# A four-stage transformer kernel: int8 products behind the second weighted sum, and the last but one projection between the last scores

### What is the reference?

```python
x = x + xattn0(ln(x), ctx, itok)   # 16 heads of 32; a token sees 4 neighbouring keys of 128, chosen by itok
x = x + int8_ffn(ln(x), rhs)       # scales by row and by column, round to +-127, product, scale back
x = x + xattn1(ln(x), ctx, ctx)    # 16 heads of 32 over all 128 keys, with biases
x = x + switch_ffn(ln(x))          # top-1 of 8 experts, 256 slots each, 512 -> 2048 relu -> 512

# switch_ffn(x): a token that finds no slot keeps its own value
logits = x @ w_switch + b_switch
routes = softmax(logits).argmax(-1)
pos = position of the token among those of its expert
keep = pos < capacity
y = relu(buf[slot] @ w1 + b1) @ w2 + b2
out = where(keep, y_flat[slot], x) * (pmax / pmax)
```

### Which lines change?

In the loop: int8 products 3 and 4 (j = 2, 3) follow the second weighted sum; the two int8 transposes use two different banks, so the first waits for the context copies of the group behind it and not for its residual; the last two product banks are swapped. ScalarE takes the high parts of the context behind the logits. The high and low parts of the second layer's output weight are made later in iteration 9, the reciprocal of the int8 column scales (iteration 1) later too. The 16 loads that zero the slot table, all of iteration 4, ahead of its inverse rows, go by fours to the ends of iterations 2 to 5. Behind the loop: projection of group 14 between the last scores and weighted sums of group 15; inverse of group 15, scaling, plain rows, scatter, choice and placing take other places in their queues.

```diff
-            return st_bank[0] if s >= LAST - 1 and j % 2 else o_bank
+            return st_bank[0] if (s, j) in ((LAST - 1, 2), (LAST, 1), (LAST, 3)) else o_bank
...
-        f_bank = (st_bank[0], st_bank[1], o_bank, q_bank)
+        z_bank = (pv_bank, o_bank)
+        f_bank = (st_bank[0], st_bank[1], q_bank, o_bank)
...
# SyncE, loop
-                if i == 4:
-                    sp.wait_ge(zrow_done, 1)
-                    for n in range(E * RT):
-                        load(slot_tiles[n, :, :], zrow[:, :], slot_zero)
...
+                if 2 <= i < 6:
+                    sp.wait_ge(zrow_done, 1)
+                    for n in range(NSUB * (i - 2), NSUB * (i - 1)):
+                        load(slot_tiles[n, :, :], zrow[:, :], slot_zero)
...
# GpSimd, behind the loop
-            scatter_rows(LAST - 2)
             tail_root(LAST - 1, 0)
             bias_xb(LAST, 0)
             bias_xb(LAST, 1)
             tail_root(LAST - 1, 1)
+            scatter_rows(LAST - 2)
...
# ScalarE, loop
                     if i == 0:
+                        k_high(1, 0)
                         wo_high(0)
-                    if i == NSUP + 1:
-                        wo_high(1)
...
-                    if fr and not route_tail:
+                    if fr:
                         q_high(F, 1)
+                    if route_tail:
+                        logits_bias(TT)
                     if int8_tail:
                         z_copy(TT, 1)
+                    if i == NSUP + 1:
+                        wo_high(1)
                     if oo:
                         for m in range(KC):
                             c_high(O, m)
-                    if fr and route_tail:
-                        q_high(F, 1)
-                    if route_tail:
-                        logits_bias(TT)
...
# ScalarE, behind the loop
             c_copy(LAST, 1)
+            for m in range(KC):
+                c_high(LAST - 1, m)
             exps(LAST, 2)
             logits_bias(LAST - 2)
             c_copy(LAST, 2)
             exps(LAST, 3)
-            for m in range(KC):
-                c_high(LAST - 1, m)
...
# VectorE, loop
+            def rhs_inverse():
                 step(v.reciprocal(xn[:, 1, :], rscale[:, :]))
...
-                    if i == NSUP + 1:
-                        wo_low(1)
...
                         q_low(F, 1)
                         row_max(F, 0)
+                    if i == NSUP + 1:
+                        wo_low(1)
+                    if i == 1:
+                        rhs_inverse()
...
# VectorE, behind the loop
-            inverse(LAST, 0)
-            inverse(LAST, 1)
             residual(LAST - 1, 0)
             choose(LAST - 2)
             residual(LAST - 1, 1)
-            place_tokens(LAST - 2)
             tail_stat(LAST - 1, 0)
+            inverse(LAST, 0)
+            inverse(LAST, 1)
             residual(LAST - 1, 2)
             tail_shift(LAST - 1, 0)
+            place_tokens(LAST - 2)
+            residual(LAST - 1, 3)
+            tail_stat(LAST - 1, 1)
+            tail_shift(LAST - 1, 1)
+            for m in range(KC):
+                c_scale(LAST, m)
+            for m in range(KC):
+                c_low(LAST, m)
             for j in range(NSUB):
                 plain(LAST - 2, j)
-            residual(LAST - 1, 3)
-            tail_stat(LAST - 1, 1)
-            for m in range(KC):
-                c_scale(LAST, m)
-            tail_shift(LAST - 1, 1)
-            for m in range(KC):
-                c_low(LAST, m)
             residual(LAST, 0)
-            choose(LAST - 1)
             residual(LAST, 1)
             tail_stat(LAST, 0)
+            choose(LAST - 1)
             residual(LAST, 2)
             tail_shift(LAST, 0)
             residual(LAST, 3)
             tail_stat(LAST, 1)
+            tail_shift(LAST, 1)
             place_tokens(LAST - 1)
-            tail_shift(LAST, 1)
...
# TensorE
                 if m == 2 and 0 <= s - 3 < NSUP:
-                    pe.wait_ge(f_deq, NSUB * (s - 2))
+                    pe.wait_ge(f_deq, NSUB * (s - 2) - 1)
...
             def int8_transpose(s, h):
                 pe.wait_ge(f_z, NSUB * s + 2 * h + 2)
                 if h == 0:
+                    pe.wait_ge(craw_done, KC * (s + 2))
+                else:
                     pe.wait_ge(res_done, NSUB * (s + 1))
-                else:
-                    pe.wait_ge(f_T_evac, 2 * s + 1)
-                bank = o_bank[:, :].bitcast(bf16)
+                bank = z_bank[h][:, :].bitcast(bf16)
...
+                    if mid:
+                        weighted(i, 1)
                     if int8_tail:
                         int8_product(TT, 2)
                         int8_product(TT, 3)
                     if mid:
-                        weighted(i, 1)
 
                         scores(i, 2)
...
             route_logits(LAST - 2)
+            project_out(LAST - 1, 0)
             weighted(LAST, 2)
             scores(LAST, 3)
             logits_back(LAST - 2)
+            project_out(LAST - 1, 1)
             weighted(LAST, 3)
-            project_out(LAST - 1, 0)
-            project_out(LAST - 1, 1)
+            project_out(LAST - 1, 2)
             route_counts(LAST - 2)
-            project_out(LAST - 1, 2)
             project_out(LAST - 1, 3)
```

More of the change, by code:

```diff
@@ L454, in _ @@
                         bias_rows(O + 1, j)
+                if 2 <= i < 6:
+                    sp.wait_ge(zrow_done, 1)
+                    for n in range(NSUB * (i - 2), NSUB * (i - 1)):
+                        load(slot_tiles[n, :, :], zrow[:, :], slot_zero)
             inverse_rows(LAST - 1)
             bias_rows(LAST - 1, NSUB - 1)
-            inverse_rows(LAST)
             bias_rows(LAST, 0)
             bias_rows(LAST, 1)
+            inverse_rows(LAST)
+            bias_rows(LAST, 2)
+            bias_rows(LAST, 3)
             for j in range(NSUB):
                 plain_rows(LAST - 2, j)
-            bias_rows(LAST, 2)
-            bias_rows(LAST, 3)
             sp.wait_ge(q_done, KC * NS)
@@ L779, in z_copy @@
                 wait(act, f_acc, NSUB * s + 2 * h)
-                a.activation(zT[:, :, :, :].rearrange("p a k t -> p (a k t)"), o_bank[:, :].bitcast(bf16),
+                a.activation(zT[:, :, :, :].rearrange("p a k t -> p (a k t)"), z_bank[h][:, :].bitcast(bf16),
                              ACT.Copy).then_inc(f_T_evac, 1)
@@ L855, in _ @@
                     if i == 0:
-                        k_high(1, 0)
                         k_high(1, 1)
@@ L1196, in residual @@
                         dve.wait_ge(x2_store[j], 16 * NSUP)
+                    if s == LAST:
+                        dve.wait_ge(r_plain, NSUB * (LAST - 1 - NSUP))
                 v.tensor_tensor(xs_of(s)[:, j, 0:D], out_bank(s, j)[:, :], xb[:, j, :], ALU.add).then_inc(res_done, 1)
@@ L1665, in weighted @@
                     wait(pe, inv_done, 2 * s)
+                    if 0 <= s - 2 < NSUP:
+                        pe.wait_ge(f_T_evac, 2 * (s - 2) + 1)
                 elif m == 1 and NSUP <= s - 2 < LAST - 2:
@@ L1690, in project_out @@
                         pe.wait_ge(rt_evac, NSUB * (s - NSUP))
-                wait(pe, res_done, NSUB * s + j - (s >= LAST - 1 and j > 0))
+                if s == LAST or (s, j) == (LAST - 1, 3):
+                    pe.wait_ge(res_done, NSUB * s + j - (j > 0))
+                else:
+                    wait(pe, res_done, NSUB * s + j)
                 c_hi, c_lo = c_of(s)[1:]
@@ L1717, in int8_product @@
                     pe.wait_ge(exp_done, HPC * KC * (s + 2) + j + 1)
-                elif j == 3:
+                elif j == 2:
                     pe.wait_ge(q_lo_done, KC * (s + 3) + 2)
```

### What did one profiled run look like?

The page is one execution under the profiler, slowest core; times in us unless marked ns, Lnnn a source line. Parts: engine busy times, 40 slices in busy tenths (PEclk is TensorE's granted clock), DMA queues, the critical chain, the costliest instruction groups (busy, mean ns, idle before and its releaser), DMA issues.

```text
span 1323.5 us, 21134 instructions
## 1 busy us (share of the span) xinstructions
PE 1174.9 (89%) x7688; PEld 854.1 (65%) x7704; DVE 905.9 (68%) x1548; ACT 693.2 (52%) x1053; POOL 310.0 (23%) x330
## 2 busy tenths in 40 slices
PE   6887999969999999799899999755499999999996
PEld 4553656536565566466566666344499999999995
DVE  6457887767777877868788877475466666665662
ACT  3443466554655756655645554522354655566461
POOL 6221141414421211412222222132201201110110
PEclk9999899989999999999999999877699999999999
DMA  8113134171330541332342332264657458547710
GB/s 277 61 35 102 28 111 123 61 233 60 102 105 33 153 113 33 105 89 90 88 140 83 90 101 73 50 202 164 210 175 250 158 211 309 192 156 270 275 55 17
DMA packets 84852, 171.49 MB, mean 130 GB/s; under 512 B 9219, under 2 KB 9859, under 8 KB 82720
## 3 DMA queue, kind: packets, MB, share of 16 engines
q1 hardware_dynamic: 80928, 162.20, 38.4%
q0 software_dynamic: 3840, 8.18, 1.7%
HBM read 140.64 MB, written 34.18 MB: 132 GB/s over the span
## 4 chain that ended last, share of the span: by engine, by line
PE 57%; DVE 24%; issue 7%; ACT 4%; DMA 3%; POOL 2%; SPq 1%; DVEq 0%; ACTq 0%; POOLq 0%
PE bank L296 14%; PE bank L298 14%; PE bank L297 14%; DVE negm L1112 7%; PE bank L1646 3%; DVE inv L1168 2%; PE bank L1674 2%; PE bank L1678 2%; DVE c_full L1176 2%; DVE xs L1197 2%; PE bank L1721 2%; SPq L324 1%; PE bank L1603 1%; DMA c_full<-inv_scratch 1%; DVE amax L1217 1%
## 5 line engine op out<-in xcount | busy, mean ns | idle before, releaser
L703 ACT ACTIVATE probs<-bank 128x512 f32<-128x512 f32 x256 | 131.9, 602 | 92.2 <-PE bank L1653 92.1
L1112 DVE TENSOR_REDUCE negm<-bank 128x4 f32<-128x512 f32 x256 | 158.4, 682 | 0.4 <-PE bank L1609 0.4
L296 PE MATMUL bank<-tT_hi,w_hi 128*128 128x256 f32 x512 | 145.7, 285 | 2.0 <-DVE tT_lo L1467 2.0
L297 PE MATMUL bank<-tT_lo,w_hi 128*128 128x256 f32 x512 | 145.7, 285 | 0.0
L298 PE MATMUL bank<-tT_hi,w_lo 128*128 128x256 f32 x512 | 145.7, 284 | 0.0
L296 PE MATMUL bank<-xT_hi,wq_hi 128*128 128x512 f32 x256 | 108.7, 424 | 3.3 <-DVE qT_lo L1155 2.5
L1461 DVE TENSOR_TENSOR w_lo<-w_raw,w_hi 128x2048 fp32r<-128x2048 f32 x32 | 73.3, 2290 | 55.2 <-ACT w_hi L962 55.2
L962 ACT ACTIVATE w_hi<-w_raw 128x2048 fp32r<-128x2048 f32 x32 | 61.2, 1912 | 84.2 <-PE bank L298 84.2
L296 PEld LDWEIGHTS bank<-tT_hi,w_hi 128*128 128x128 f32 x512 | 99.0, 193 | 3.5 <-issue 2.3
L297 PE MATMUL bank<-xT_lo,wq_hi 128*128 128x512 f32 x256 | 100.7, 394 | 0.0
L296 PE MATMUL bank<-w_hi,h_hi 128*128 128x512 f32 x256 | 100.6, 393 | 0.0
(11 more groups left out here) (241 smaller groups left out, 2690.0 us busy)
## 6 DMA issues: line engine op xcount, KB each, us to landing
w_raw<-in_w SPq DMA_DIRECT2D x64, 1024.0 KB, 11.2
c_full<-inv_scratch SPq DMA_DIRECT2D x60, 256.0 KB, 4.6
xa<-in_x SPq DMA_DIRECT2D x32, 256.0 KB, 3.4
xb<-in_x SPq DMA_DIRECT2D x32, 256.0 KB, 2.8
x_scratch<-xs SPq DMA_DIRECT2D x32, 256.0 KB, 2.0
xa<-x_scratch SPq DMA_DIRECT2D x32, 256.0 KB, 3.8
xb<-x_scratch SPq DMA_DIRECT2D x32, 256.0 KB, 3.1
out<-xn SPq DMA_DIRECT2D x28, 256.0 KB, 2.8
```

The costliest lines, as they stand in the source:

```text
L296: nc.tensor.matmul(out, a_hi, b_hi, start=start, stop=False)
L297: nc.tensor.matmul(out, a_hi, b_lo, start=False, stop=False)
L703: a.activation(probs[:, g, :], st_bank[g][:, :], ACT.Exp).then_inc(exp_done, 1)
L1112: v.tensor_reduce(negm[:, j, :, m], r_bank(m, j)[:, :].rearrange("p (g k) -> p g k", g=HPC), AX.X, ALU.max, negate=True).then_inc(max_done, 1)
```

### What were the times without the change?

| | |
|---|---|
| median of 3 runs | 1326.08 us |
| profiled execution, its time / its span | 1325.21 us / 1323.5 us |
| PE busy | 1174.9 us (89%) |
| VectorE (DVE) busy | 905.9 us (68%) |
| ScalarE (ACT) busy | 693.2 us (52%) |
| GpSimd (POOL) busy | 310.0 us (23%) |
| mean granted TensorE clock | 0.962 |
| chain that ended last | PE 57%, DVE 24%, issue 7%, ACT 4%, DMA 3% |
| PE busy, clock, from 300 to 400 us | 96.08 of 100 us, 1.00 |
| PE busy, clock, from 850 to 900 us | 34.26 of 50 us, 0.83 |
| PE busy, clock, from 900 to 950 us | 18.94 of 50 us, 0.59 |

### What happened to the run time?

The edit saved 3.5% of the run time.

The kernel takes 1279.11 us (median, 1276.43 to 1283.39, 4 runs) against 1326.15 us before (1324.26 to 1326.80). The ratio is 0.9651 with a 95% interval of 0.9619 to 0.9682, so 46 us are gone. The profiled execution took 1276.43 us; its span is 1274.7 us.

What follows compares the result with a forecast made beforehand. The prediction took TensorE to set the loop's pace, busy 96 of 100 us. Terms of 15, 10, 3, 3, 1 and 12 us sum to 44 us; with 5 held back it said 1287 us, range 1272 to 1304.

Steps and rivals of the forecast that it cites:

- The 5 us held back: Whole kernel: 5 us kept off the 44 us sum for orders in which VectorE becomes the limit.
- The zeroing loads: Iteration 4: VectorE stands 9.30 us for inverse rows queued behind sixteen zeroing loads; spreading them by fours gains 10 us.
- Behind the loop: After the loop: last group's scaling starts 8 to 9 us sooner, later choice and last shift give 3 more; together 12 us.
- The 3 us that the prediction gave to the later choice and the last shift: Behind the loop: the choice no longer blocks a residual and the last shift goes ahead of placing, 3 us more.
- The int8 order: Eight int8 iterations: TensorE's waits for the residual and the copied transposes go, 1.9 us each, 15 us.
- The routing iterations: Routing iterations: logits moved ahead of the context's high part only shorten a wait that the row maxima follow, 1 us.
- The weights: Iteration 1: reciprocal out from ahead of the queries' low part, 3 us; iteration 9: wait for weight's high part goes, 3 us.
- The way that the prediction named to the other side: Four iterations: zeroing loads each push the next inverse rows back some 4 us while VectorE closes int8 iterations; about 1332 us.

### Why was the prediction right, and in which terms it was not?

Main cause: idle time removed at five separate places in the queues, with no work saved. The parts put in one at a time gave 12.8 us (weights, keys and a reciprocal in iterations 0, 1 and 9), 12.1 (everything behind the loop), 9.8 (order of the int8 work), 6.2 (ScalarE's order in the routing iterations) and 5.8 (zeroing loads spread). They sum to 46.7 us; the whole change gave 46 us, 1279.11 against 1326.15. So the parts add up within the noise, which is about 7 us for the sum (an estimate from the five intervals; by plain differences of medians the parts sum to 43.5 us and the whole is 47.0). In single stretches they don't: the stretch behind the loop lost 13.4 us alone and 10.8 in the whole change, iteration 0 6.2 and 3.3. The prediction was 1287 us, 1272 to 1304, from a sum of 44 us less 5 held back. Direction and range were right. That the sum came out within 3 us is in part luck: two terms were 12 us too small together, two were 9.4 us too large. The 5 us held back for a VectorE that becomes the limit weren't needed.

**The zeroing loads: the mechanism right, the size too high.** The prediction said that iteration 4 stands because the inverse rows queue behind sixteen zeroing loads, worth 10 us. Iteration 4 alone shrank by just that, from 60.73 to 50.70 us. With all sixteen left in iteration 4 but put behind the inverse rows, it took 50.73 us and the kernel gained 10.9 us: the queue's order was the cost, not the bytes of the sixteen loads. SyncE was busy 11.38 us with issuing them, and even then 6.4 us passed from the issue of the inverse rows' store (280.09) to that of their load (286.50), against 1.8 us when nothing was ahead (270.45 to 272.22). The Trainium skill, "DMA: Bandwidth & Descriptors", section "Queues, rings and completion order", says that on each DMA engine descriptors are consumed in ring order; the 6.4 against 1.8 us agree with it. Spread as the change does it, the loads gave 5.8 us.

**Behind the loop: right, 12 us predicted and 12.1 measured, with the reason incomplete.** The scaling of the last group starts 43.32 us after the last row maxima instead of 52.35, 9 us sooner as said. The prediction named the wait for GpSimd and the plain rows as what stands ahead of that scaling and took two early projections along, without saying that either needs the other. The new places alone gave 3.2 us; the early projections without them cost 6.2 us, since one projection then waited 5.89 us for a residual behind the inverse. Only together do they give 12: the projections let the residuals come early enough for the inverse to stand behind them, and the new places let VectorE take those residuals. The 3 us that the prediction gave to the later choice and the last shift were not measured by themselves.

**The int8 order: too high, 15 us predicted, 9.8 measured.** The prediction took the same 1.9 us for each of eight iterations, since VectorE's long run "hangs on TensorE's products and queries, so it moves forward too". (It read both waits as 1.2 us; the rows give 5.8 us in 5 times and 4.0 us in 4, so 1.2 and 1.0 on average.) With this part alone, six iterations lost 1.6 to 2.1 us, and iterations 3 and 7 lost 0.45 us and nothing. In those two VectorE waited for the inverse rows to come back from DRAM (2.84 and 1.79 us), so the second query's low part came no sooner, and TensorE's products waited 1.59 and 1.12 us for it. (Iteration 4, where VectorE stands 9.89 us for these rows, lost 1.6 us all the same; why was not traced.) In iteration 7 a second wait of 1.12 us, for the low part of the first query, took the rest; it stands ahead of the scaling that needs the inverse rows, and it was there with the whole change too, where iteration 7 lost 1.02 us. Even the eight iterations of that one execution lost 10.6 us together and not 15.

**The routing iterations: wrong, 1 us predicted, 6.2 measured.** The step that failed is that the prediction counts only the logits as moved ahead of the context's high parts, and says that this shortens a wait which the row maxima follow. The query's high part had moved too, and it is on the chain: high part, low part, row maxima, third scores. It had stood behind 2.44 us of high parts. The logits' wait was real as well: TensorE's second weighted sum stood 7.8 us in five times for their copy. With ScalarE's order alone that wait is gone, the row maxima come sooner, and five iterations lost 7.55 us together. Both moves are needed for that: in iteration 12 the third scores had waited 0.68 us for the row maxima even behind the late weighted sum.

**The weights: half of it missed, 6 us predicted, 12.8 measured.** Iteration 1 (3 us said, 2.6 measured alone) and iteration 9 (3 said, 2.95 measured) were right. Iteration 0 wasn't in the sum at all, though the diff puts the second layer's keys ahead of the output weight there. TensorE had waited 3.02 us for their low part, and then ran eight products in 3.57 us, at a granted clock of 0.50, that take 2.00 us at 1.00 without the wait. With this part alone the iteration shrank from 53.41 to 47.21 us: 3.02 us of wait, 1.57 us of slower products, and 1.63 us of clock ahead of them that the edit doesn't touch. The full clock is 2.4 GHz; a share under 1.00 means that part of the stretch ran at 1.2 GHz. The Trainium skill, "TensorE: Matmul & The Clock Gate", section "HAM oscillation — how this bites in real kernels", describes a wait for data that is followed by work at the lower clock; the 3.57 against 2.00 us behind the 3.02 us wait agree. In the kernel with the whole change the wait is gone and the products take 2.00 us as well, but the 13.56 us ahead of them ran at a granted clock of 0.75, where the kernel with the weights alone took 10.65 us at 1.00. So iteration 0 took 50.16 us, and only half of the 6.2 us arrived.

The way that the prediction named to the other side, zeroing loads that push back the inverse rows of four iterations by 4 us each, showed in one at most, and smaller: with the loads spread alone VectorE's scaling in iteration 3 came 1.9 us later, and the iteration took 55.74 us instead of 52.27. It took 54.62 us in the kernel with the weights alone, too, which has no zeroing load near it; there the scaling came 0.8 us later. In both, the granted clock in the 4 us behind TensorE's wait was 0.6 and not 1.00, and the two lengths differ by just the 1.1 us of the scaling. So some 1.6 us of either growth is clock; how much of the 1.9 us is the loads' stays open. With the whole change VectorE waited 0.7 to 1.0 us for the inverse rows in iterations 4 to 6, and these took 49.2 to 50.5 us, no longer than the int8 order alone makes iterations 5 and 6.

### What carries over to other kernels?

Measure each iteration by a marker that ends it and compare the lengths: one odd iteration (60.7 among 50 to 52 us) was here a bulk transfer ahead of a small one that the chain needs, and behind it the bulk cost nothing. When a diff reorders a queue, list every operation that changes sides with another, also those that its description doesn't name, and look for each in the chain; the two missed terms here were such moves. An operation taken earlier pays only if what frees its bank or follows it moves along: half a reordering made this kernel slower.

### What was not expected of the hardware?

A wait of TensorE can cost more than its length: 3.02 us of waiting came with 1.57 us of slower products behind it (3.57 against 2.00 us for the same eight, at a granted clock of 0.50 against 1.00). The price isn't fixed: behind the same wait of 3.0 us these eight took 2.48 to 3.78 us in the eight kernels that have it. The clock also fell to 0.50 early in iteration 0 of the kernel with the whole change, behind waits of 1.54 and 0.73 us, and stayed at 1.00 there in the kernel with the weights alone, which has the same two waits. And so the lengths of untouched iterations vary with where the clock falls: iteration 0 took 51.95 us at a granted clock of 0.97 in one kernel and 54.79 us at 0.91 in another, with the same instructions in it.
